# Sixteen merged-weight rows per transfer: written to every eighth partition, or to sixteen neighbouring ones

## What was changed

Put j used to write partitions r, r + 8, r + 16, ... (16 of them, with r = j mod 8). It now writes partitions 16r to 16r + 15. So that the right rows arrive there, the host lays the task sets out in another order: merge r now takes rows 16r to 16r + 15 of each set in place of rows r, r + 8, and so on. With `P` = 128, `GROUPS` = 8, `ROWS` = 16 and `HALF` = 8 the number of transfers, their bytes, their runs of 1156 float32 and the order of the work are as before.

```diff
                 def put_in_place(j):
                     half, r = j // GROUPS, j % GROUPS
                     sp.wait_ge(out_of[j % 2], 16 * (j // 2 + 1))
-                    sp.dma_start(merged[r:P:GROUPS, HALF * half:HALF * (half + 1), :],
+                    sp.dma_start(merged[ROWS * r:ROWS * (r + 1), HALF * half:HALF * (half + 1), :],
                                  merged_dram[j].rearrange("(q b) c -> q b c", b=HALF)).then_inc(placed[j % 2], 16)
...
     task = np.stack([joined(*(f[f"L2_ffn_T{x}"][e] for x in ("W1", "W2", "b1", "b2"))) for e in range(8)])
-    o["task"] = task.reshape(P, 8, -1)
+    o["task"] = task.reshape(8, 8, 16, -1).transpose(0, 2, 1, 3).reshape(P, 8, -1)
```

## What the kernel has to compute

```python
def _L2_ffn_ref(hidden_states, gate_w1, gate_b1, gate_w2, gate_b2, W1, b1, W2, b2, TW1, Tb1, TW2, Tb2):
    x = hidden_states                                  # (16, 256, 128)
    h = jax.nn.relu(jnp.einsum('bsh,oh->bso', x, gate_w1) + gate_b1)
    g = jnp.einsum('bso,eo->bse', h, gate_w2) + gate_b2
    g = g.mean(axis=1)                                 # (16, 8): one weight for each item and task set
    mW1 = W1 + jnp.einsum('be,efh->bfh', g, TW1)
    mb1 = b1 + g @ Tb1
    mW2 = W2 + jnp.einsum('be,ehf->bhf', g, TW2)
    mb2 = b2 + g @ Tb2
    u = jax.nn.gelu(jnp.einsum('bsh,bfh->bsf', x, mW1) + mb1[:, None, :])
    out = jnp.einsum('bsf,bhf->bsh', u, mW2) + mb2[:, None, :]
    return out
```

## Where the time went without the edit

| | us |
|---|---|
| three runs | 2667.08, 2666.74, 2658.0 |
| median | 2666.74 |
| profiled execution: its own time, its span | 2667.08, 2665.2 |

### One profiled run, no edit

One profiled execution on the slowest core, in us unless ns is written; L12 is line 12 of the kernel. 1 busy time (PEld: TensorE's weight loads), 2 busy tenths in 40 slices (PEclk: granted clock), 3 DMA queues, 4 the chain that ended last, 5 costly groups with the idle time before them and its releaser, 6 DMA issues. The chain is left out here.

```text
span 2665.2 us, 61737 instructions
## 1 busy us (share of the span) xinstructions
PE 2473.7 (93%) x19594; PEld 2044.4 (77%) x19656; DVE 1886.4 (71%) x5964; ACT 1462.8 (55%) x4035; POOL 643.7 (24%) x1166
## 2 busy tenths in 40 slices
PE   7999999998999989999998999978998787999888
PEld 5788888887888789999997888855666475666666
DVE  5777777776777477888887766756776346677687
ACT  5788888887444355566665333324555443455543
POOL 0000000001111100001110011126776045777322
PEclk9999999999999899999999999979999897999999
DMA  3200000002000344555554000046553826555000
GB/s 123 34 1 1 0 0 1 1 1 63 6 2 0 96 153 156 171 167 171 172 167 126 8 2 0 1 133 186 152 151 87 234 81 167 152 151 152 23 15 16
DMA packets 196812, 221.53 MB, mean 83 GB/s; under 512 B 12900, under 2 KB 180212, under 8 KB 195076
## 3 DMA queue, kind: packets, MB, share of 16 engines
q1 hardware_dynamic: 196612, 219.11, 28.3%
HBM read 118.42 MB, written 100.12 MB: 82 GB/s over the span
## 5 line engine op out<-in xcount | busy, mean ns | idle before, releaser
L890 DVE TENSOR_REDUCE a_nmax<-bank 128x2 f32<-128x512 f32 x256 | 164.9, 686 | 150.2 <-PE bank L825 150.1
L1463 ACT ACTIVATE a_p<-a_p,a_nmax 128x256 f32<-128x256 f32 x256 | 128.4, 502 | 200.7 <-DVE a_nmax L1664 198.8
L313 POOL TENSOR_TENSOR delta<-y,arena 128x256 f32<-128x256 f32 x30 | 23.1, 770 | 846.7 <-ACT y L306 846.7
L2176 ACT ACTIVATE a_p<-bank 128x1024 f32<-128x1024 f32 (+1 forms) x256 | 193.4, 808 | 21.1 <-PE bank L2236 16.8
L1767 ACT ACTIVATE f_silu<-bank 128x512 f32<-128x512 f32 x128 | 76.7, 599 | 205.4 <-PE bank L153 204.8
L2116 POOL TENSOR_SCALAR_AFFINE_SELECT a_p<-a_p 128x512 f32<-128x512 f32 x256 | 162.7, 636 | 0.0
L2394 DVE TENSOR_REDUCE a_nmax<-bank 128x4 f32<-128x1024 f32 x128 | 155.5, 1215 | 3.6 <-PE bank L2223 3.3
L1144 ACT ACTIVATE f_hidden<-bank,arena 128x512 f32<-128x512 f32 x128 | 87.7, 686 | 125.4 <-PE bank L153 125.4
L1218 PEld LDWEIGHTS bank<-arena,f_hidden 128*128 128x128 f32 x1024 | 134.1, 192 | 22.5 <-issue 4.7
L1218 PE MATMUL bank<-arena,f_hidden 128*128 128x128 f32 x1024 | 143.5, 280 | 6.7 <-DVE f_acc L1285 2.7
L734 ACT CAST a_qk<-bank 128x256 fp32r<-128x256 f32 x256 | 95.1, 371 | 92.4 <-PE bank L153 92.4
(11 more groups left out here) (376 smaller groups left out, 7727.7 us busy)
## 6 DMA issues: line engine op xcount, KB each, us to landing
pos_dram<-a_pos SPq DMA_DIRECT2D x128, 383.0 KB, 2.8
a_stack<-rows_dram SPq DMA_DIRECT2D x128, 320.0 KB, 4.1
rows_dram<-a_cut SPq DMA_DIRECT2D x192, 192.0 KB, 2.5
a_shifted<-pos_dram SPq DMA_DIRECT2D x128, 256.0 KB, 2.6
merged_dram<-f_staged SPq DMA_DIRECT2D x16, 578.0 KB, 4.9
f_merged<-merged_dram SPq DMA_DIRECT2D x16, 578.0 KB, 6.3
gate<-gates_dram SPq DMA_DIRECT2D x32, 256.0 KB, 11.2
arena<-in_task SPq DMA_DIRECT2D x4, 1156.0 KB, 8.6
```

Source lines behind the costliest of these rows:

```text
L890: dve.tensor_reduce(nmax[:, at.ring(2), h, :], s_ps[h][:].rearrange("p (t k) -> p t k", t=NT), AX_X, ALU.max, negate=True).then_inc(s["nma ...
L1463: i = act.activation(p[:, at.ring(4), t, :], p[:, at.ring(4), t, :], ACT.Exp, bias=nmax[:, r, t:t + 1], accum_out=sums[:, r, t:t + 1])
L2176: act.activation(p[:, b4.ring(2), first:end], sT_ps[:, first:end], ACT.Exp).then_inc(s["exp"], 1)
```

## Measured

New time over old: 1.0125, so slower.

| | before | changed |
|---|---|---|
| median, us (four runs each) | 2662.37 | 2696.03 |
| lowest to highest | 2657.45 to 2667.08 | 2690.95 to 2698.86 |
| ratio, 95% interval | | 1.0125, 1.0095 to 1.0154 |
| profiled execution: span | 2665.2 | 2695.2 |

The kernel became slower by 1.25%; the forecast was 2694 us. Its instructions are the same on every engine and in the same order.

The account below looks back on a forecast made before the run. The prediction took a chain of transfers, with both halves ending on puts, as the bound. Losses of 15.6 and 12.9 us, less 1.5 us for overlap, added 27 us to 2666.7 us: 2694 us, range 2671 to 2710.

Parts of the forecast that it names:

- the copies' waits: Near 2100 us, copies into the staging buffers were read as waiting up to 6.61 us for the store before last.
- a narrower SBUF side costs more: For each put, a block covering one eighth of the partition range was estimated to cost 1.9 to 3.8 us more.
- the prediction's starting point: A put lands in 5.4 us at best, a 128-partition store in 3.5 us; the narrow SBUF side was said to cost 1.9 us.
- The price of one put: Each put to a block of neighbours was to take 2.6 us more at the likeliest, between 1.9 and 3.8 us.
- The sum: First half 15.6 us plus second half 12.9 us, together 28.5 us, less some 1.5 us for overlap of put and store.
- The first half: Before the first add, some six pairs of put and store at 2.6 us more each: 15.6 us lost.
- The second half: From first to ninth add, 38.3 us would become 8 x (3.8 + 2.6) = 51.2 us of transfers, 12.9 us more.

## Looking back

### Why the prediction was right

The prediction was 2694 us, and the kernel took 2696.03 us.

The main cause of the loss: every put (the transfer that writes 16 merged rows to their partitions) lands later when its 16 partitions are direct neighbours, and the add that opens each half waits for a put. The median put lands in 10.2 us in place of 6.3, and the stage took 148.8 us in place of 123.5.

**What bounds the stage: right.** The prediction said that both halves of the merged-weight stage end on the puts. With the change the first add of the base waits 12.17 us for the eighth put and the ninth waits 12.31 us for the sixteenth (6.85 and 2.85 us before). With the block of neighbours in the second half alone only the second of these waits grew, to 12.04 us. Its reading of the copies' waits, up to 6.61 us before, holds for VectorE; ScalarE's copies waited up to 7.3 us.

**The cause: the placement of the puts, nothing else in the change.** Bytes, runs and counts are the same. The host's new order of the data with the old placement, which puts rows in the wrong partitions, took 2670.88 us beside 2670.77 us for the kernel before: no loss.

**What it is about a block of 16 neighbours: the reason was wrong.** The prediction reasoned that a narrower SBUF side costs more, by the share of the partition range that a put covers. With 16 partitions two apart, inside a quarter of the range, the kernel took 2671.32 us beside 2670.77 us, and the puts landed in 6.3 us at the median, as before. Nor is the prediction's starting point shown, that a put's 1.9 us over a store (5.4 against 3.5 us at best) come from its narrow side: put and store also run in opposite directions, and no run separates the two.

What slows the block is not that its partitions have no step, either. With most puts going to partitions three apart the kernel took 2685.04 us beside 2669.53 us, and the last four landed in 8.9 us at the median, against 5.8 for two apart and 10.9 for the block, part of which is time behind the put ahead. The Trainium skill, page "SBUF — State Buffer", section "Door 1: The DMA port swizzle", maps partitions to 16 ports: sets eight apart and two apart both reach 8 ports with two partitions on each, those three apart put three on their fullest, and a block reaches 4 ports with four on each. The traces agree in order: with two, three and four on the fullest port the last two puts landed 2.8 to 3.0, 3.6, and 4.1 to 4.3 us apart. They do not agree in size or packet by packet. By that map three partitions of the last put three apart (81, 90 and 93) have a port of their set to themselves, yet fifteen of its sixteen packets, one for each partition, took 4.5 to 4.9 us, as long as the block's at the median (4.7 us). The page also gives 104 GB/s for partitions 0 to 15; the changed kernel's puts, 578 KB (591,872 bytes) every 5.12 us to 6.16 us in full flow, come to 116 to 96 GB/s, so the faster pace is above that figure. That ports are the cause is therefore argued and not shown.

**The price of one put: near, by luck.** It was set at 2.6 us more, from 1.9 to 3.8, for the wrong reason above. The fastest put went from 5.4 to 7.7 us, 2.3 us more, and the median put from 6.3 to 10.2 us, 3.9 us more. In full flow the distance between puts in the first half went from 3.8 us to between 5.1 and 6.2 us, 1.3 to 2.4 us more, where the sum had 2.6.

**The sum: near, with parts too high and too low.** The first half was to lose 15.6 us, six times 2.6. It lost 14.4 (56.3 - 41.9), in a second execution 16.1 (58.0 - 41.9): the eighth put left 45.8 us after the first gate value in place of 35.5, 10.4 us later by the unrounded times, and took 4.0 us longer to land (10.4 in place of 6.4). The second half was to lose 12.9 us and lost 9.3 (47.6 - 38.3), in the second execution 10.7. Its distance between puts was right: from the ninth put at 2134.12 us to the sixteenth at 2177.53 us it was 6.2 us at the mean, where the sum had 6.4. What was wrong is the count. The sum laid eight such distances behind the first add, but the ninth put left 5.2 us ahead of that add (2139.36 us), and seven follow it. The merges did not slow down there: the last store left 29.0 us after the first add before and 28.9 us after it in the changed kernel. The rest of the stage, in which nothing is transferred and for which the prediction had no term, grew from 43.3 to 45.0 and 45.7 us, with TensorE's mean granted clock at 0.96 before and 0.90 and 0.84 after (1 is full speed). With the block in the second half only the kernel lost 9.7 us between the adds and 6.9 us in the whole.

**The total: partly luck.** The forecast added 27 us to 2666.7 us. The measured loss between medians was 33.7 us, from 2662.37 us, and 31.0 us in a second comparison. A start 4.3 us too high and a loss 6.7 us too low nearly cancel.

**What stays open.** The traces show 25.3 us (148.8 - 123.5) and 27 to 29 us lost in the stage, the medians 33.7 and 31.0 us in the whole. Behind the stage nothing is lost: from its last bias sum to the end of the span the kernel before took 464.1 us, the changed one 463.3 and 463.4 us. Ahead of it, where no instruction differs, the first gate value came at 2083.08 us and 2085.85 us in the two traces of the changed kernel, and between 2077.55 and 2083.51 us in the five others. Whether that is scatter was not settled; the intervals of the two comparisons, 0.95 to 1.54% and 0.88 to 1.52%, hold the loss in the stage by itself, the first of them only at its lower edge.

### What to carry to other kernels

When a transfer writes a few partitions of SBUF at full length, do not choose direct neighbours without a measurement: here sixteen neighbours cost 31.0 to 33.7 us over sixteen transfers, while sixteen partitions two apart or eight apart cost the same as each other. A transfer with unchanged bytes and runs can take 1.6 times as long to land by its destination alone (10.2 us against 6.3 at the median), and the stores between such puts landed later too (8.7 us against 4.9), so look at landing times and at what waits for them before calling such an edit neutral. Whether the loss reaches the end is read from the first instruction that needs the last landing: here the two adds, which already waited 6.85 and 2.85 us.

### What the runs showed of the hardware that was not expected

- Puts to partitions three apart were far slower than those two apart: 8.9 us against 5.8 us at the median of the last four, with the same bytes. The very last put landed in 8.8 us, nearly as late as a block of neighbours in the same place (8.7 to 9.3 us).
- The queue's own instruction for a put is shorter for a block of neighbours, 318 ns at the median, than for sets eight apart (477 ns) or two apart (492 ns), while its transfer is the slowest of the three.
- Two traces of the same changed kernel moved the puts of the first half at different paces: 6.0 to 6.3 us apart all through in one, 6.2 and then 5.1 us apart in the other.
